# Attention and top-2 experts on one core: slots transposed three tiles ahead, expert numbers packed six to a word, a fill of 480 columns, and the last sums shared by two engines

### Which function is being tuned?

```python
xn = _layernorm(x, axis=-1)
# attention
scores = jnp.einsum('bqd,bkd->bqk', q, k) * d ** (-0.5)
attn = jax.nn.softmax(jnp.where(causal, scores, -jnp.inf), axis=-1)
# experts
probs = jax.nn.softmax(jnp.einsum('bsd,de->bse', xn, Wr) + br, axis=-1)
topv, topi = jax.lax.top_k(probs, 2)
gate = jnp.sum(jax.nn.one_hot(topi, 16) * topv[..., None], axis=-2)
h = jax.nn.relu(jnp.einsum('bsd,edh->bseh', xn, W1) + b1)      # 128 -> 512, 16 experts
y = jnp.einsum('bseh,ehm->bsem', h, W2) + b2                    # 512 -> 128
out = x + attn_out + jnp.einsum('bse,bsem->bsm', gate, y)
```

### What does the change do?

Seven edits, all in the streams written by hand:

- VectorE packs six expert numbers into one whole number below 2 to the 24 (`weighted`, `words`), so 47 numbers are eight words. TensorE, VectorE and ScalarE read all eight words once, ahead of the loop, and take a number out with a division and a remainder in registers.
- Slots are transposed and split three tiles ahead (`AHEAD`) and not two; the split slots have four buffers (`NXS`).
- At the end of attention the order of `high` and `low` is shifted by one, `low(2)` stands behind `attended(NT - 2)`; TensorE reads the words ahead of `attend(NT - 2)`, and its two warming products (`KEEP_WARM`) are gone.
- The fill behind each store of `ybuf` has 480 columns; the last one, and one ahead of the scatter, are dropped.
- TensorE's sum of part i is added behind `combine` of the next part.
- Of part 3, VectorE combines the first tile and TensorE sums the second.
- Parts are sent out in the order `DONE`.

```diff
-    NHB, NYB, NXS, NPB = 3, 6, 3, 4
+    NHB, NYB, NXS, NPB = 3, 6, 4, 4
+    AHEAD = 3
+    IN_WORD = 6
+    WORDS = TILE_COLS // IN_WORD
-    KEEP_WARM = 2
-        tick = sb("tick", [P, 2, 352], F32)
+        tick = sb("tick", [P, 2, 480], F32)
+        def summed(c):
+            return TYL * c + (c == NPE - 1), TYL * c + TYL
+        def words_on(engine):
+            _, got = nc.values_load_multi_w_load_instructions(
+                words[0:1, :], engines=[engine], min_val=0, max_val=16 ** IN_WORD - 1,
+                skip_runtime_bounds_check_because="sums of numbers below 16")
+            return got
+        def expert_of(got, j):
+            return got[j // IN_WORD] // 16 ** (j % IN_WORD) % 16
-        HIGH = {12: (0,), 13: (1, 2), 14: (3, 4)}
-        LOW = {13: (0,), 14: (1, 2)}
+        HIGH = {12: (0, 1), 13: (2,), 14: (3, 4)}
+        LOW = {13: (0, 1)}
+        DONE = [NPE] + [n for i in range(1, NPE) for n in (NPE + i, i - 1)] + [NPE - 1]
...
# GpSimd, loop
-                pool.memset(tick[:, j % 2, :], 0.0).then_inc(room_made, 1)
+                if j < TILES - 1:
+                    pool.memset(tick[:, j % 2, :], 0.0).then_inc(room_made, 1)
...
# VectorE, rows_of_tiles (all engines' numbers come from here)
+                step(dve.tensor_tensor(weighted[:, :, :], pO[1][:, 0:TILE_COLS].rearrange("p (w n) -> p w n", n=IN_WORD),
+                                       sixteens[:, None, :].broadcast_to([P, WORDS, IN_WORD]), ALU.mult))
+                    dve.tensor_reduce(words[:, :], weighted[:, :, :], AX.X, ALU.add).then_inc(words_done, 1)
                 dve.tensor_copy(erow[:, 0:2 * TILE_COLS], pO[1][:, 0:2 * TILE_COLS]).then_inc(erow_done, 1)
...
             attended(NT - 2)
+            low(2)
...
# VectorE, loop
-                if j + 2 < TILES:
-                    slot_parts(j + 2)
+                for i in range(j + AHEAD if j else 2, min(j + AHEAD + 1, TILES)):
+                    slot_parts(i)
                 if j >= 2:
                     y_of(j - 2)
...
# VectorE, end
             for i in range(NPE):
-                combine(NPE + i)
-                add_sums(i)
+                combine(NPE + i, range(TYL * (NPE + i), TYL * (NPE + i) + TYL)).then_inc(res_done, 1)
+                if i >= 1:
+                    add_sums(i - 1)
+            combine(NPE - 1, range(TYL * (NPE - 1), summed(NPE - 1)[0])).then_inc(shared_done, 1)
+            dve.wait_ge(shared_done, 1)
+            add_sums(NPE - 1)
...
# TensorE
+            pe.wait_ge(words_done, 1)
+            got = words_on(mybir.EngineType.PE)
             attend(NT - 2)
+            addresses(0)
...
-            pe.wait_ge(exp_done, NT)
-            keep_busy(KEEP_WARM)
             slot_transpose(0)
             slot_transpose(1)
             weigh(NT - 1, FIRST, TB).then_inc(o_done, 1)
-            addresses(0)
             for j in range(TILES):
                 hidden(j)
                 if j >= 2:
                     result(j - 2)
-                if j + 2 < TILES:
-                    slot_transpose(j + 2)
+                for i in range(j + AHEAD if j else 2, min(j + AHEAD + 1, TILES)):
+                    slot_transpose(i)
                 addresses(j + 1)
```

More of the change, by code:

```diff
@@ L568, in _ @@
                     high(e)
-            act.wait_ge(erow_done, 1)
+            act.wait_ge(words_done, 1)
             act.wait_ge(tables_done, 1)
-            ids = {}
+            got = words_on(mybir.EngineType.Activation)
             for j in range(TILES):
[L574 to L580, removed]
+                e = act.snap(expert_of(got, j), min_val=0, max_val=E - 1)
+                bias_of = [b1t[:, bass.ds(e, 1), c:c + 1].rearrange("p a c -> p (a c)") for c in range(NCH)]
                 for b in bias_of:
@@ L679, in flat @@
                 return a.rearrange("p e t -> p (e t)")
+            for n in range(IN_WORD):
+                dve.memset(sixteens[:, n:n + 1], float(16 ** n))
             moments(0)
@@ L746, in rows_of_tiles @@
                 dve.wait_ge(erow_made, 1)
+                step(dve.tensor_tensor(weighted[:, :, :], pO[1][:, 0:TILE_COLS].rearrange("p (w n) -> p w n", n=IN_WORD),
+                                       sixteens[:, None, :].broadcast_to([P, WORDS, IN_WORD]), ALU.mult))
+                with nc.allow_low_precision(reason="whole numbers below 2 to the 24"):
+                    dve.tensor_reduce(words[:, :], weighted[:, :, :], AX.X, ALU.add).then_inc(words_done, 1)
                 dve.tensor_copy(erow[:, 0:2 * TILE_COLS], pO[1][:, 0:2 * TILE_COLS]).then_inc(erow_done, 1)
@@ L862, in slot_parts @@
                                   ALU.subtract).then_inc(xs_lo, 1)
-            ids = {}
             def y_of(j):
[L867 to L874, removed]
+                e = dve.snap(expert_of(got, j), min_val=0, max_val=E - 1)
+                factor = unscale[:, bass.ds(e, 1)]
+                bias = b2t[:, bass.ds(e, 1), :].rearrange("p a d -> p (a d)")
                 dve.lower_ap(factor)
@@ L1116, in _ @@
             ids = {}
-            def load_ids(j):
-                if j % IDS == 0:
-                    z = min(j + IDS, TILES)
-                    _, got = nc.values_load_multi_w_load_instructions(
-                        erow[0:1, j:z], engines=[mybir.EngineType.PE], min_val=0, max_val=E - 1,
-                        skip_runtime_bounds_check_because="the numbers of experts are clamped")
-                    ids.update(zip(range(j, z), got))
             def slot_transpose(j):
@@ L1214, in _ @@
                 pe.wait_ge(pairs_in[c], 16)
-                for i in range(TYL):
-                    t = TYL * c + i
+                a, z = summed(c)
+                for t in range(a, z):
+                    i = t - a
                     for k in range(K):
```

30 lines of the change are left out of this document (18 added, 12 removed).

### What does the profiler show before the change?

How to read it: one execution, slowest core, us unless ns; L and a number is a source line. 1 busy time by engine, 2 the same in 40 slices (tenths; PEclk the granted TensorE clock), 3 DMA queues, 4 the chain that set the end, 5 groups by cost and what they waited for, 6 DMA issues and landing times.

```text
span 171.9 us, 4903 instructions
## 1 busy us (share of the span) xinstructions
PE 149.3 (87%) x1392; PEld 130.6 (76%) x1392; DVE 109.5 (64%) x437; ACT 112.8 (66%) x335; POOL 114.7 (67%) x196
## 2 busy tenths in 40 slices
PE   5788989997599997899797999799999999989561
PEld 5655645776477687799696899799998899979450
DVE  1799757966866686579669677666535344434573
ACT  3587979888565675299597675887687576457000
POOL 7425888888888881008595578598687866876930
PEclk9999999999999999999999999999999999999999
DMA  4659999954115722535555411001010001010894
GB/s 137 157 216 408 407 409 410 301 151 190 51 47 163 147 64 57 112 85 129 118 123 121 117 47 49 18 3 43 32 35 30 29 18 37 23 43 18 296 308 128
DMA packets 24649, 22.69 MB, mean 132 GB/s; under 512 B 5649, under 2 KB 18331, under 8 KB 24496
## 3 DMA queue, kind: packets, MB, share of 16 engines
q1 hardware_dynamic: 22096, 18.14, 35.1%
q0 software_dynamic: 2528, 4.24, 7.1%
HBM read 16.02 MB, written 7.32 MB: 136 GB/s over the span
## 4 chain that ended last, share of the span: by engine, by line
PE 70%; DVE 10%; issue 5%; DMA 4%; ACT 4%; POOL 3%; DVEq 1%; SPq 1%; POOLq 0%
PE pOO L1180 23%; PE pOO L1081 8%; PE pS L1048 8%; PE pS L1167 7%; PE pS L1169 5%; PE pS L1168 5%; PE pT L1135 4%; PE pT L1061 4%; DMA w<-pairs_dram 3%; PE pS L1000 2%; PE pOO L972 1%; DVE xT L860 1%; DVE xT L861 1%; DMA pairs_dram<-ybuf,pair 1%; ACT xT L479 1%
## 5 line engine op out<-in xcount | busy, mean ns | idle before, releaser
L588 ACT ACTIVATE xT<-pS,b1t 128x128 f32<-128x128 f32 x188 | 54.3, 385 | 27.8 <-PE pS L1169 27.7
L453 POOL DMA_INDIRECT pairs_dram<-ybuf,pair x47 | 47.2, 1005 | 33.7 <-DVE ybuf L880 28.2
L1180 PE MATMUL pOO<-w,xT 128*128 x376 | 51.8, 281 | 0.2 <-DVE ybuf L880 0.2
L1180 PEld LDWEIGHTS pOO<-w,xT 128*128 128x128 f32 x376 | 45.5, 192 | 0.3 <-issue 0.3
L445 POOL DMA_INDIRECT slots_dram<-rows,slotrow x32 | 31.3, 979 | 13.5 <-POOL tick L447 7.8
L1167 PE MATMUL pS<-xT,w1hi 128*128 128x128 f16 x188 | 34.1, 220 | 6.0 <-DVE xT L861 4.5
L1169 PE MATMUL pS<-xT,w 128*128 128x128 f16 x188 | 33.9, 219 | 0.0
L1168 PE MATMUL pS<-xT,w1hi 128*128 128x128 f16 x188 | 33.9, 219 | 0.0
L860 DVE CAST xT<-pT 128x128 f16<-128x128 f32 x47 | 13.5, 288 | 28.8 <-PE pT L1135 23.9
L1167 PEld LDWEIGHTS pS<-xT,w1hi 128*128 x188 | 21.3, 113 | 8.6 <-DVE xT L861 6.1
L1081 PEld LDWEIGHTS pOO<-v,probsT 128*128 128x128 f32 x144 | 17.9, 191 | 9.5 <-issue 7.2
(11 more groups left out here) (148 smaller groups left out, 219.1 us busy)
## 6 DMA issues: line engine op xcount, KB each, us to landing
w<-in_L_ffn_W SPq DMA_DIRECT2D x8, 1024.0 KB, 8.9
slots<-slots_dram SPq DMA_DIRECT2D x47, 65.0 KB, 2.0
w<-pairs_dram SPq DMA_DIRECT2D x8, 256.0 KB, 5.4
slots_dram<-slots SPq DMA_DIRECT2D x16, 65.0 KB
xin<-in_L_attn_x SPq DMA_DIRECT2D x4, 256.0 KB, 3.1
b2t<-in_L_ffn_b SPq DMA_DIRECT2D x1, 1024.0 KB
out<-xin SPq DMA_DIRECT2D x8, 128.0 KB, 2.2
pairs_dram<-ybuf,pair POOLq DMA_INDIRECT x47
```

Of the source, the lines that this page charges most:

```text
L453: pool.indirect_dma_start(pairs_dram, bass.IndirectOffsetOnAxis(ap=pair[:, j:j + 1], axis=0), ybuf[:, j % NYB, :], None, bounds_check=NT * ...
L588: ins = nc.scalar.activation(hid[:, j % NHB, here], pA(j)[:, here], ACT.Relu, bias=bias_of[c])
L1180: ins = pe.matmul(pO[r % 2][:, 0:D], hid[:, r % NHB, c * P:(c + 1) * P], second_weights(r, c), start=(c == 0), stop=(c == NCH - 1))
```

### What were the times without the change?

| | us |
|---|---|
| median of three runs | 174.63 (174.34 to 175.57) |
| the profiled execution | 173.69 |
| its span, first to last instruction | 171.9 |

### What was predicted before the run?

TensorE was taken as the bound, 1.725 us a tile plus 6.6 us of stops. Terms -1.8 - 2.3 - 1.2 + 0.4 + 0 + 0.1 = -4.8 gave 168.9 profiled, 169.8 beside the median, range 165.5 to 174.8.

### Faster or slower?

The edit saved 3.7% of the run time.

The changed kernel takes 167.22 us (median of four runs, 166.75 to 167.58), the kernel before 174.90 beside it; the ratio is 0.963, with an interval of 0.958 to 0.968. The forecast was 169.8 in a range of 165.5 to 174.8. The profiled execution took 166.94, its span is 165.2 (171.9 before).

The account below looks back on a forecast made before the run.

Parts of the forecast that it names:

- The reads: Loop: three block reads of expert numbers go from TensorE, VectorE and ScalarE; -1.8 us, between -1.9 and -1.0.
- Slots three ahead: Loop: `hidden` no longer waits for late split slots, `result` waits for `y_of` instead; -2.3 us, between -4.0 and 0.
- 480 columns: Loop: GpSimd's longer fill may hold signals 0.13 us longer at three stops; +0.4 us, between 0 and +3.0.
- the sum by that rule: Whole kernel: if the fill holds neither ScalarE nor VectorE, a longer one costs nothing and the sum is 0.4 lower.
- The first rival: Loop: late signals come from GpSimd's 1.57 drifting against TensorE's 1.725; at 1.70 stops vanish; -7.1, 167.5 us, chance 0.27.
- slower rival: Loop: signals pass when GpSimd pauses; fuller rounds make them wait another round; +4.2, 178.8 us, chance 0.14.
- The result that the end waits for: Tile 41, end of loop: the copy ahead of `y_of(41)` waits nearer the mean 1.04 than 2.21; -1.2, between -1.3 and 0.
- Start of the loop: Attention's end to first tiles: about 1 us freed, but tile 4's slots delay `hidden(2)`; 0, between -0.4 and +0.5.
- The end: Combining parts behind the loop: VectorE's 1.1 wait goes, more work follows part 7; +0.1 us, between -0.6 and +0.6.
- a start of `hidden(2)` behind 73.6: Start of the loop: sign that the forecast is wrong; `hidden(2)` was expected at 73.1 to 73.2 us.
- a granted clock below 1.00 where the warming products stood: End of attention, where TensorE's warming products were dropped: a sign that the forecast is wrong; no size given.

Follow-up runs that it names:

- the repetition: The changed kernel timed once more with nothing changed, beside later runs on the same chip: 167.49 us, ratio 0.956 to the kernel before.
- two of the runs with its start: The changed kernel without any fill behind the stores, 178.03 us, and with fills of 480 columns on one partition, 178.63 us.

### Why was the prediction right, and where not?

**The reads,** -1.8: right. No stop at tiles 12, 24 and 36; 1.69 where they are left in beside a fill of 480. One or two more register instructions per tile cost nothing in the loop (1.727 a tile).

**Slots three ahead,** -2.3, and **480 columns,** +0.4: these are the steps that failed, and they failed together. The prediction had the fill as what holds the signals ("if signals wait for a fill's end they wait 0.13 longer") and the copies as what helps. It is the other way round. The fill alone takes 4.0 out of the loop and brings 6.5 us on its chip; the copies alone bring about 1, since `result` then waits for `y_of`, as the prediction said, and for longer; with the fill, two tiles ahead do. What I read as "released as a fill ends" was a coincidence of the 352 columns: the signals come out some 0.4 behind the store, and a fill of 480 leaves them the time to do so. The fill itself took 534 and not 559, the round 1.66 and not 1.70.

The Trainium skill (SBUF — State Buffer, section Who interferes with whom) has it that a fill takes nothing from ScalarE or from VectorE's copy; the sum by that rule, 0.4 lower than mine, was nearer. That a fill can also give something the run without one shows: a ratio of 1.022, against 0.963 and 0.956 with it.

**The first rival** had the outcome, 167.5, with the loop's stops gone altogether, and the wrong cause: rounds of 1.80 that drift through the tile have hardly any late signals. It had a chance of 0.27 and the forecast 0.37. What was said for it, tiles in 1.725 for ten in a row, isn't in the trace of the kernel before: the longest such row is six tiles, 14 to 19. The **slower rival,** that gaps of GpSimd let signals through and a fuller round closes them, fell too: with 640 columns GpSimd is idle for 0.17 a round, as before, and the signals are in time. That a signal gets out between stores, or else waits for another round, is so; but the fill belongs to that gap and doesn't close it.

**The result that the end waits for,** -1.2: right in what waits, not in why it waits less, and 1.8 in size. The prediction had the wait fall to its mean by a shift of the loop against the stores; it fell because the signal is in time. With no late signal the copy waits 0.68, less than the mean of 1.04 that I took, since that mean had the late ones in it.

**Start of the loop,** 0: measured +1.54, beyond its bounds. The prediction named the transpose of tile 4 as what `hidden(2)` stands behind, which is so, but had it wait for the slots. It left out that VectorE's read had moved ahead of the split of tile 2 (only TensorE's was costed), and that seven register instructions stand behind a blocked transpose and not beside running products, 1.1 us from the transpose to `hidden(2)`. With the read moved 0.6 to 0.9 comes back, and only then is it the slots that are waited for.

**The end,** +0.1: +0.05 with the time to the first read, -0.22 and +0.27. The +0.27 has no cause shown; that stretch takes 2.2 to 2.7 over the traces. The clock fell in the end. Windows of the changed kernel (us of the window, then busy us and count of PE, PEld, DVE, ACT and POOL; the granted clock, DMA share and GB/s behind them):

```profile
154.00:156.00 2.00, 0.47 (x4) 0.50 (x5) 1.57 (x5) 0.00 (x0) 1.74 (x3) 1.00 0.99 292
156.00:158.00 2.00, 1.41 (x12) 1.21 (x12) 1.57 (x5) 0.00 (x0) 1.83 (x3) 1.00 0.97 309
158.00:160.00 2.00, 0.93 (x7) 0.74 (x6) 1.56 (x5) 0.00 (x0) 0.40 (x1) 0.91 1.06 366
160.00:162.00 2.00, 2.00 (x11) 1.99 (x10) 1.76 (x6) 0.00 (x0) 0.00 (x0) 0.50 0.80 231
```

From 160 us on TensorE ran at 0.50, its lower level of 1.2 GHz, after it had been busy for 0.47, 1.41 and 0.93 of three stretches of 2 us, waiting for the reads of the pairs in between. In the repetition the clock was 1.00 to the end, and from the first read on it took 13.64 against 13.57: it cost nothing that shows.

The terms' errors: -2.8 in the loop, -0.6 at the last result, +1.5 in the start; together -1.9, which takes the forecast's -4.8 to -6.7. That the sum came into the range is in part luck: the errors partly cancel. The prediction had named a start of `hidden(2)` behind 73.6 as a sign that it is wrong, and it came at 74.64. Another sign, a granted clock below 1.00 where the warming products stood, didn't come in the changed kernel's own two traces, but some 5 us behind that place in two of the runs with its start (0.50 from 74.8 on, 1.3 and 1.5 us); whether the products had kept it away isn't shown.

### What carries over to other kernels?

When a consumer starts as some unrelated instruction ends, that instruction may be what frees it as well as what blocks it; or it may only coincide with what does. One run without it and one with more of it tell, and so does looking whether the start moves with the instruction's end, before buffers are spent on covering the delay. When a block read is moved from a loop to its start, look at every engine's copy of it, and at what stands behind each in its queue: here TensorE's queue, blocked on a wait, did its register work only behind it, for 1.1 us. And a term at the end of a kernel is read from its own stretch of the trace: the same loop took 1.05 longer in a kernel that differed only behind it.

### What did the runs show of the hardware that was not expected?

TensorE's signals come late, by up to 3.1 us, while GpSimd's indirect stores of the loop follow one another, and fills of GpSimd between the stores let them out: in the changed kernel lateness sums up to 85 us without a fill, 67 with 352 columns, 5 to 11 with 480, 4 with 640, and 96 with 480 columns on one partition only, each with the same code otherwise. From 71 us on no signal is late ahead of the loop's first store or behind its last one, and none of VectorE and ScalarE is late at all. Beside the 32 indirect DMAs of the attention part, with fills of 256 columns, one signal of 520 is late in the 14 traces, by 0.44. The Trainium skill (Perfetto Trace Analysis, section Per-instruction lifecycle: what the profiler-reported window actually captures) puts a product's signal behind the acknowledgement of its writes by PSUM, and says that the end that the profile shows is an estimate; whether it is that acknowledgement that is held, no run here shows.

Open is how a store holds a signal, and why those of the loop do and those of attention hardly do; how much of the fill's effect is the pause that it makes and how much its writes; why lateness differs so much between kernels with the same stores and fills (6 and 16 late signals for the changed kernel, 43 with slots two ahead, 60 with another end behind the loop); and whether some other instruction of GpSimd, shorter or with fewer writes, would do as well. None of it was tried.

Reading eight numbers into registers took 843 ns on VectorE and 778 on TensorE, against 850 to 1377 for twelve on TensorE.
